# Gates of the delta rule as 16 value columns, decays from split logs, and 19-column solve weights

**Profile.** One profiled execution on the slowest core, in us unless ns is written; L12 is line 12 of the kernel. 1 busy time (PEld: TensorE's weight loads), 2 busy tenths in 40 slices (PEclk: granted clock), 3 DMA queues, 4 the chain that ended last, 5 costly groups with the idle time before them and its releaser, 6 DMA issues. The chain is left out here.

```text
span 2021.3 us, 52149 instructions
## 1 busy us (share of the span) xinstructions
PE 1769.4 (88%) x22817; PEld 1573.1 (78%) x22817; DVE 1084.5 (54%) x2346; ACT 672.3 (33%) x1389; POOL 299.6 (15%) x302
## 2 busy tenths in 40 slices
PE   5677786799999999999999999778999889777589
PEld 4466675579888999999999989566788778767468
DVE  3655555584546545545555455545534454442885
ACT  3344444432223222223223232354333333223133
POOL 0322232610000000000000000332222222100540
PEclk9788898899999999999999999788776877655579
DMA  4100000100001000000000000100000000001001
GB/s 142 50 2 1 0 0 2 65 21 22 22 1 43 1 22 21 22 22 22 22 21 22 1 1 1 34 2 2 3 4 3 3 3 4 4 4 47 1 7 44
DMA packets 9943, 36.03 MB, mean 18 GB/s; under 512 B 3056, under 2 KB 5896, under 8 KB 7176
## 3 DMA queue, kind: packets, MB, share of 16 engines
q1 hardware_dynamic: 9736, 32.96, 4.7%
HBM read 30.47 MB, written 2.49 MB: 16 GB/s over the span
## 5 line engine op out<-in xcount | busy, mean ns | idle before, releaser
L1042 ACT ACTIVATE hidden<-bank,moe_b 128x512 f32<-128x512 f32 (+1 forms) x320 | 213.3, 668 | 537.1 <-PE bank L934 526.1
L951 PE MATMUL bank<-moe_w2h,hidden_hi 128*128 128x256 f32 x1216 | 345.7, 284 | 0.0
L951 PE MATMUL bank<-moe_w2l,hidden_hi 128*128 128x256 f32 x1216 | 344.0, 283 | 0.0
L951 PE MATMUL bank<-moe_w2h,hidden_lo 128*128 128x256 f32 x1216 | 344.0, 283 | 0.0
L934 PE MATMUL bank<-x_hi,moe_w1h 128*128 128x512 f32 (+1 forms) x640 | 243.8, 381 | 2.9 <-ACT hidden L1042 2.8
L934 PE MATMUL bank<-x_lo,moe_w1h 128*128 128x512 f32 (+1 forms) x640 | 242.5, 379 | 0.0
L934 PE MATMUL bank<-x_hi,moe_w1l 128*128 128x512 f32 (+1 forms) x640 | 242.0, 378 | 0.0
L951 PEld LDWEIGHTS bank<-moe_w2h,hidden_hi 128*128 128x128 f32 x1216 | 233.1, 192 | 5.9 <-DVE residual L1076 4.3
L951 PEld LDWEIGHTS bank<-moe_w2l,hidden_hi 128*128 128x128 f32 x1216 | 233.2, 192 | 1.2
L951 PEld LDWEIGHTS bank<-moe_w2h,hidden_lo 128*128 128x128 f32 x1216 | 233.2, 192 | 0.0
L1076 DVE SCALAR_TENSOR_TENSOR residual<-bank,gates,residual 128x256 f32<-128x256 f32 x152 | 73.4, 484 | 290.4 <-PE bank L951 290.4
(11 more groups left out here) (284 smaller groups left out, 3531.5 us busy)
## 6 DMA issues: line engine op xcount, KB each, us to landing
moe_w<-in_moe_w SPq DMA_DIRECT2D x16, 1024.0 KB, 4.8
patches<-in_patches SPq DMA_DIRECT2D x8, 864.0 KB, 4.5
out<-residual SPq DMA_DIRECT2D x19, 128.0 KB, 1.7
ffn_w<-in_ffn_w SPq DMA_DIRECT2D x2, 1024.0 KB, 6.4
att_w<-in_att_w SPq DMA_DIRECT2D x1, 1536.0 KB, 5.9
delta_w<-in_delta_w SPq DMA_DIRECT2D x1, 1280.0 KB
tok_w<-in_tok_w SPq DMA_DIRECT2D x1, 768.0 KB, 4.1
delta_wvf<-in_delta_wvf SPq DMA_DIRECT2D x1, 272.0 KB
```

Of the source, the lines that this page charges most:

```text
L951: mm = nc.tensor.matmul(bank[4 + n % 3][:, 0:D], left, right, start=(i == 0), stop=(i == len(passes) - 1))
L1042: nc.scalar.activation(H[:, i % 4, 0:n], bank[i % 4][:, 0:n], ACT.Relu, bias=b1[:, x, f:f + 1]).then_inc(acted, 1)
```

**Starting point.**

| what | value |
|---|---|
| time, median of 3 | 2027.8 us (2023.66 to 2028.45) |
| the profiled execution's own time | 2023.33 us |
| its span in the profile | 2021.3 us |
| granted clock of TensorE over the span | 0.876 of full speed |
| PE (matmuls) busy | 1769.4 us, 88% |
| DVE (VectorE) busy | 1084.5 us, 54% |
| ACT (ScalarE) busy | 672.3 us, 33% |
| POOL (GpSimd) busy | 299.6 us, 15% |

**Computes.**

```python
q = silu(x @ Wq)
k = silu(x @ Wk)
v = silu(x @ Wv)
log_f = jax.nn.log_sigmoid(x @ Wf)          # Wf, Wgamma: (256, 16), one column per head
gamma = -jax.nn.sigmoid(x @ Wgamma)
k = l2norm(k.reshape(b, n, H, HD))          # H = 16 heads of HD = 16
gk = jnp.broadcast_to(log_f[..., None], (b, n, H, HD))
a = k * gamma[..., None] * jnp.exp(gk)
def step(S, inp):                           # scanned over the 38 tokens
    qt, kt, vt, at, gkt = inp
    Sp = S * jnp.exp(gkt)[..., None]
    u = jnp.einsum('bhk,bhkv->bhv', at, Sp) + vt
    S = Sp + jnp.einsum('bhk,bhv->bhkv', kt, u)
    o = jnp.einsum('bhk,bhkv->bhv', qt, S)
```

**Patch.** The gamma and f gates are no longer projected in the layout of q and k. The value product gets 16 more columns (gamma beside f), and sigmoids of both, taken with those of the values, make a scale of one number per token and head. The scores are taken with k in place of `a`, and the scale goes onto rows: the coefficient rows of the inverse, and the remainder of the solve. The logs of the decays are split in high and low parts, each multiplied in one pass, where before one fp32 matmul took them. The inverse's weights in the first and the second half of the solve have 19 columns in place of 32. The order of the work is set anew on TensorE, ScalarE and VectorE, `DECAYS` goes from 2 to 4, values have 3 buffers in place of 2, and two of five weight splits go. The arrays that the host lays out stay as they were. Shown here is the core.

```diff
-    Q, K, GAMMA, F, O = range(5)
+    Q, K, O = range(3)
     with ExitStack() as ctx:
         identr = sb(ctx, "ident_r", [P, P], F32R)
-        wh = sb(ctx, "delta_wh", [P, 5, HALVES, D], F32R)
-        wl = sb(ctx, "delta_wl", [P, 5, HALVES, D], F32R)
-        wvfh = sb(ctx, "delta_wvfh", [P, HALVES, D + HEADS], F32R)
-        wvfl = sb(ctx, "delta_wvfl", [P, HALVES, D + HEADS], F32R)
+        wh = sb(ctx, "delta_wh", [P, 3, HALVES, D], F32R)
+        wl = sb(ctx, "delta_wl", [P, 3, HALVES, D], F32R)
+        wvfh = sb(ctx, "delta_wvfh", [P, HALVES, KINDS], F32R)
+        wvfl = sb(ctx, "delta_wvfl", [P, HALVES, KINDS], F32R)
...
+                nc.vector.tensor_copy(wvf[:, :, D + HEADS:KINDS],
+                                      w[:, 2].rearrange("p k (g d) -> p k g d", d=HD)[:, :, :, 0]).then_inc(scaled, 1)
...
-                            + [(w[:, n], wh[:, n], wl[:, n]) for n in range(5)])
+                            + [(w[:, n], wh[:, i], wl[:, i]) for i, n in enumerate((0, 1, 4))])
...
-DECAYS = 2
+DECAYS = 4
+KINDS = D + 2 * HEADS
...
-    jobs = ((K, 0), (K, 1), (Q, 0), (Q, 1), (GAMMA, 0), (F, 0), (GAMMA, 1), (F, 1))
+    jobs = ((K, 0), (K, 1), (Q, 0), (Q, 1))
...
                 nc.tensor.matmul(bank[4 + b % 2][:, 0:CT], identb[:, :], spread(past[:, :], 1, HPH),
                                  start=True, stop=False)
-                nc.tensor.matmul(bank[4 + b % 2][:, 0:CT], after[:, :],
-                                 MS[:, b % 2].rearrange("p g t -> p (g t)"),
-                                 start=False, stop=True).then_inc(d_log, 1)
+                for part in range(2):
+                    mm = nc.tensor.matmul(bank[4 + b % 2][:, 0:CT], after[:, :],
+                                          MS[:, b % 2, part].rearrange("p g t -> p (g t)"),
+                                          start=False, stop=(part == 1))
+                mm.then_inc(d_log, 1)
...
+                for r in range(4):
+                    nc.tensor.matmul(psum[half(r // 2), r % 2, 0:HALF],
+                                     GZ[block_rows(r), z % 3].rearrange("p i g -> p (i g)"),
+                                     ident[block_rows(r), r * HB:r * HB + HALF], start=True, stop=True)
...
-                        mm = nc.tensor.matmul(psum[rows, j, place(lane)],
-                                              TS[rows, lane * HALF:lane * HALF + HB], vh_y[rows, lane, :],
+                        mm = nc.tensor.matmul(psum[PAD * s:PAD * s + HALF, j, place(lane)],
+                                              TS[rows, lane * HALF:(lane + 1) * HALF], vh_y[rows, lane, :],
...
-                        mm = nc.tensor.matmul(psum[rows, j, place(lane)],
-                                              TS[rows, lane * HALF:lane * HALF + HB], RX[rows, lane, :],
+                        mm = nc.tensor.matmul(psum[PAD * s + HB:PAD * s + HB + HALF, j, place(lane)],
+                                              TS[rows, lane * HALF:(lane + 1) * HALF], RX[rows, lane, :],
...
             low_part(0)
+            low_part(1)
             first_half(0)
+            project(0)
             first_half(1)
-            project(0)
-            low_part(1)
-            remainder(0)
             project(1)
             low_part(2)
-            remainder(1)
+            remainder(0)
             project(2)
             low_part(3)
-            second_half(0)
+            remainder(1)
             project(3)
             low_part(4)
+            second_half(0)
+            decay(0)
             second_half(1)
-            project(4)
-            project(5)
-            output()
-            project(6)
-            project(7)
+            decay(1)
             key_norm(0)
             key_norm(1)
-            decay(0)
-            decay(1)
+            output()
+            decay(2)
             score(0)
+            decay(3)
             inverse_out(0)
-            decay(2)
+            decay(4)
+            score(1)
+            decay(5)
             inverse_out(1)
-            decay(3)
-            score(1)
+            decay(6)
+            score(2)
+            decay(7)
             inverse_out(2)
-            decay(4)
-            decay(5)
-            score(2)
-            decay(6)
-            decay(7)
             score(3)
...
-                nc.scalar.activation(SV[:, p, :], bank[VALUE_BANKS[p]][:, 0:D], ACT.Sigmoid).then_inc(v_sig, 1)
+                nc.scalar.activation(SV[:, p, :], bank[VALUE_BANKS[p]][:, 0:KINDS], ACT.Sigmoid).then_inc(v_sig, 1)
...
             nc.scalar.preload_act_table_set("natural_log_exp_and_others")
-            a_of_first()
             for p in range(IP):
                 forget_parts(p)
             forget_logs()
             nc.scalar.preload_act_table_set("sigmoid_and_others")
-            first_back(0)
             sigmoid_values(0)
             sigmoid_values(1)
+            first_back(0)
+            sigmoid(0)
+            sigmoid_values(2)
             first_back(1)
-            sigmoid_values(2)
+            sigmoid(1)
             sigmoid_values(3)
-            sigmoid(0)
-            sigmoid(1)
             padded(0)
             sigmoid(2)
             padded(1)
             sigmoid(3)
             for i in range(len(spans)):
                 low_high(i)
+            nc.scalar.preload_act_table_set("natural_log_exp_and_others")
             solution(0)
+            decay(0)
             solution(1)
-            sigmoid(4)
-            sigmoid(5)
+            decay(1)
+            inverse_norms()
             high_out(0)
             high_out(1)
-            sigmoid(6)
-            sigmoid(7)
-            nc.scalar.preload_act_table_set("natural_log_exp_and_others")
-            inverse_norms()
-            decay(0)
-            decay(1)
+            decay(2)
+            decay(3)
             inverse_back(0)
-            decay(2)
+            decay(4)
+            decay(5)
             inverse_back(1)
-            decay(3)
+            decay(6)
+            decay(7)
             inverse_back(2)
-            for b in range(4, CB):
-                decay(b)
...
+                nc.vector.tensor_copy(AS[:, :, 0, :], psum[:, 0:2, 0:HALF]).then_inc(scale_in, 1)
+                dve.wait_ge(scale_in, 1)
+                nc.vector.tensor_tensor(AS[:, :, 1:HALF, :],
+                                        psum[:, 0:2, HALF:HALF * HALF].rearrange("p h (t s) -> p h t s", s=HALF),
+                                        spread(AS[:, :, 0, 1:HALF], 3, HALF), ALU.mult).then_inc(a_taken, 1)
...
-                                               op0=ALU.mult, op1=ALU.subtract).then_inc(lf_ready, 1)
+                                               op0=ALU.mult, op1=ALU.subtract).then_inc(lf_whole, 1)
+                dve.wait_ge(lf_whole, 1)
+                nc.vector.tensor_copy(LF[:, 0], LZ[:, 3]).then_inc(lf_hi, 1)
+                dve.wait_ge(lf_hi, 1)
+                nc.vector.tensor_tensor(LF[:, 1], LZ[:, 3], LF[:, 0].bitcast(F32), ALU.subtract).then_inc(lf_lo, 1)
+
+            def step_scale():
+                if c is None:
+                    return
+                dve.wait_ge(v_sig, IP)
+                nc.vector.scalar_tensor_tensor(
+                    out=GZ[:, c % 3], in0=SV[:, :, D + HEADS:KINDS], scalar=-1.0, in1=SV[:, :, D:D + HEADS],
+                    op0=ALU.mult, op1=ALU.mult).then_inc(scale_ready, 1)
...
-                flat = KT[:, m].rearrange("p b s -> p (b s)")
-                nc.vector.tensor_tensor(flat, flat, NK[:, m, :], ALU.mult).then_inc(k_unit, 1)
-
-            def a_of(m):
-                if nxt is None:
-                    return
-                dve.wait_ge(k_unit, m + 1)
-                dve.wait_ge(gf, m + 1)
-                nc.vector.scalar_tensor_tensor(
-                    out=QAn[:, m, :, 1, :], in0=KT[:, m], scalar=-1.0, in1=images(GM[:, m]),
-                    op0=ALU.mult, op1=ALU.mult).then_inc(qa_ready, 1)
...
+                scale = GZ[:, y % 3].rearrange("p i g -> p (i g)")
+                nc.vector.tensor_tensor(RX[:, lanes(j), :], bank[j][:, :].rearrange("p (l d) -> p l d", d=HD),
+                                        spread(scale[:, lanes(j)], 2, HD), ALU.mult).then_inc(r_scaled, 1)
+                dve.wait_ge(r_scaled, j + 1)
+                nc.vector.tensor_tensor(RX[:, lanes(j), :], RX[:, lanes(j), :], vh_y[:, lanes(j), :],
                                         ALU.add).then_inc(rx_ready, 1)
...
-            a_of_second()
-            for t in range(1, 6):
+            a_out()
+            for t in range(1, 5):
                 inverse_row(t)
             log_forget()
-            inverse_row(6)
-            with_values(0)
+            inverse_row(5)
             silu_of(0)
-            inverse_row(7)
-            with_values(1)
-            silu_of(1)
             values_of(0)
             values_of(1)
-            inverse_row(8)
-            silu_of(2)
+            silu_of(1)
             values_of(2)
             values_of(3)
```

(95 more changed lines are left out.)

45 lines of the change are left out of this document (15 added, 30 removed).

**Effect.** Faster: a run takes 1.7% less time than it did.

| | before | after |
|---|---|---|
| median | 2027.22 us (2023.66 to 2028.45) | 1991.78 us (1989.77 to 1994.04) |
| ratio after / before | | 0.9828, 95% interval 0.981 to 0.9847 |
| granted clock over the span | 0.876 | 0.857 |

The change gains 35 us, half of the 72 forecast, and the time lies above the stated range. The granted clock of TensorE went down and not up. The gain lies in the delta stages: in the two traces they take 548.0 us before (1304.7 to 1852.7 us, and not about 1320 to 1790 as said above) and 516.1 us after. Eight chunks are projected and eight are solved, but only five of the eleven stages do both; these five full stages gave 25.6 us of the 31.9.

The account below looks back on a forecast made before the run. TensorE was taken to pace the delta stages, VectorE closing the tail. Gains 40 + 5 + 15 + 3 + 8 + 8 less 12 gave 67 us, 72 with the clock, off 2028: 1956 us, 8 in 10 between 1926 and 1984.

Parts of the forecast that it names:

- TensorE's clock: Over the kernel: a less dense TensorE gets a higher clock, a little back, taking the 67 us saved to 72.
- TensorE sets the pace: all four projections on the path: Delta stages: 192 matmuls of four projections leave TensorE's path, 27 to 48 us, taken as 40, plus 5 for hand-offs.
- the 7.6 us that VectorE was to save there by not making a: Tail behind the output products: making a from k and the gates leaves VectorE, 7.6 us, counted as 8 in the sum.
- Inverse weights of 19 columns for 32 give 15 + 3 us: Solve loops on TensorE: sixteen second halves at about 2.5 us for 3.60 give 15 us, the first half about 3.
- The earlier place of the decays smooths the tail: Stage tail: decay products as two one-pass matmuls and placed earlier save some 8 us; two ahead of the output cost 4.
- GpSimd's doubled steps are hidden: Decay steps double from 804 ns, first four beside or before outputs; rival: they pace the tail, 2035 us, slower 0.03.
- Added work costs 12 us: Delta stages: value columns 2, scale rows and later a copy 4, remainder multiply 2, two decay products ahead of output 4.

**Why the prediction was right in direction and wrong in size.**

The kernel became 35 us faster, 1991.78 for 2027.22 us (ratio 0.9828, 0.981 to 0.9847); 72 us were forecast. The main cause of the shortfall is that the four gate projections taken off TensorE were worth 16 us and not 45: from the first score product on VectorE paces a stage (its inverse rows cut short there brought 24 us), and with TensorE's work cut the traces show a lower granted clock behind it (0.54 for 0.92). What the gain is made of, each from a run that undoes or redoes one part:

| part | forecast | measured |
|---|---|---|
| four gate projections leave TensorE | 45 us gained | 16 gained (put back: 16 slower) |
| weights of 19 columns | 18 gained | 16 gained (32 columns again: 16 slower) |
| key norms and two decay products ahead of the outputs | part of 8 gained, 4 lost | 23 gained (back to the old place: 23 slower) |
| logs split in two parts | part of the 8 gained | 7 lost (whole logs again: 7 faster) |
| TensorE's clock | 5 gained | no gain seen: mean granted clock 0.857 for 0.876 |

The four measured parts sum to 48 us (16 + 16 + 23 - 7), 13 more than the whole. Parts that share a path do not simply add, and the larger step from coefficient rows to inverse, the extra multiplication in the remainder and row 13 of the inverse, now behind the outputs, were not isolated.

A stage opens with coefficient rows and values, then come the projections and the solve, the output products, and behind them the scores, which are products of q and k. Five of the eleven delta stages both project a chunk and solve one. Their means, from TensorE's timelines, show where each part acts (us, and the mean granted clock of the second stretch):

| kernel | stage start to output products | outputs to first score | clock there | first score to stage end |
|---|---|---|---|---|
| before | 37.8 | 9.6 | 0.92 | 16.8 |
| before, four gate projections cut to one pass | 35.5 | 11.1 | 0.54 | 17.0 |
| changed | 33.8 | 6.7 | 0.80 | 18.5 |
| changed, four projections put back | 36.1 | 6.9 | 0.93 | 18.7 |
| changed, norms and two decays behind the outputs again | 32.4 | 11.8 | 0.56 | 18.6 |
| changed, whole logs | 35.0 | 6.5 | 0.90 | 17.0 |
| changed, rows 13 to 18 of the inverse cut to a corner | 34.2 | 6.5 | 0.85 | 15.2 |

**"TensorE sets the pace: all four projections on the path" failed, and this is the main cause of the shortfall.** The prediction let TensorE pace the whole stage. The 192 matmuls were priced at 40 us, and 5 for hand-offs. Put back into the changed kernel with nobody reading them they cost 16 us (ratio 0.9905). Cut to one pass of six in the kernel before, 160 matmuls for which the prediction's pace gives 33 us, they brought 7 us (ratio 0.9967); the pair behind the output products alone 5, the pair ahead alone 9. Put back, the pair ahead of the outputs made the way to them 2.3 us longer, for 3.0 at the slower pace. The pair behind left the way from the outputs to the first score nearly as it was, 6.9 us for 6.7, where it has 1.7 us of matmuls at the faster pace and 3.0 at the slower; the clock was higher there, 0.93 for 0.80. Some 14 us came in the five full stages and 3 us in the three that project and solve nothing. Two things take the rest, and their shares are not separated.

First, VectorE paces the stage from the first score on. That stretch took 16.8 us before and 17.0 us with all four projections cut short; with VectorE's rows 13 to 18 of the inverse cut to a corner, about 6 us a stage, it fell from 18.5 to 15.2 us and the changed kernel by 24 us to 1966.76, though TensorE and GpSimd did as much as before. Ahead of the first score VectorE has inverse rows of its own beside TensorE's work. Of the 7.6 us that VectorE was to save there by not making a, little is seen: from the low parts of the outputs, VectorE's first work behind them, to its last instruction it was 19.8 us in one stage before and 19.4 after, for row 13 of the inverse moved in (1.0 us) and two multiplications were held up (1.4 us, below; before, one was held up by 0.5 us). Behind the first score the changed kernel even lost time, 18.5 us a stage for 16.8. The prediction said that VectorE closes the tail and still charged TensorE's work there in full.

Second, the clock. With all four cut short, the way to the outputs shrank by 2.3 us a stage, and the way from there to the first score grew by 1.5 us with ten matmuls fewer on it, at a mean granted clock of 0.54 for 0.92. In one stage the key norms behind the outputs took 2.36 us for 1.52 and a decay product 1.22 us for 0.68: they came while the granted clock was still at half of full speed (1.2 GHz), where in the kernel before it was back at full (2.4 GHz). The mean over the span fell with them, 0.863 for 0.876. That link was seen in the traces; no run held the clock fixed. The prediction expected the opposite, that a less dense TensorE is granted more. In the trace before, stretches of 40 us with PE busy for 37.6 us were granted 0.62 and such with 32.5 us 0.87; but at the lower clock the same matmuls keep PE busy for longer, so these rows could not tell cause from effect. The Trainium skill's page "TensorE: Matmul & The Clock Gate", section "What's actually happening", has it that activity lifts the throttle and that the throttled state is the default. That a lighter kernel was granted less fits this; but these stretches of four microseconds of the kernel before, with PE busy throughout, were granted 0.50, the lower of the two levels; there page and trace differ, and the measurement decides (stretch, its length, busy us and instructions of PE, PEld, DVE, ACT and POOL, granted clock, DMA share, GB/s):

```profile
1613.00:1617.00 4.00, 4.00 (x136) 3.66 (x135) 1.43 (x5) 1.11 (x3) 1.59 (x3) 0.50 0.01 4
1617.00:1621.00 4.00, 4.00 (x108) 3.69 (x108) 3.51 (x11) 1.11 (x3) 1.27 (x2) 0.50 0.03 6
```

**"Inverse weights of 19 columns for 32 give 15 + 3 us" was right in size, with some luck.** It was read from two loops of one trace, 3.60 us for 32 columns against about 2.5 us for 19. Sixteen times that difference is 17.6 us, and not 15; the loop in question then took 2.32 us, which makes 20 us. With 32 columns put back the changed kernel became 16 us slower: a full stage grew by 2.5 us, which is what two such loops cost, and the three stages that solve and project nothing only by 0.8 us in the mean. That 18 stands near 16 is in part chance.

**"The earlier place of the decays smooths the tail" was right and far too small.** The key norms and the first decay products now stand ahead of the output products. It was priced with two other effects at 8 us, less 4 us for what now stands ahead of the outputs. With the norms and the first two decays put back behind the outputs the changed kernel took 2012.15 us, 23 us more; from the output products to the first score the mean full stage then took 11.8 us for 6.7. Part of that may be the clock, 0.56 there for 0.80, and no run separates it from the place. Ahead of the outputs they fill TensorE's wait for ScalarE's copy of the solution, and start GpSimd's next steps early; behind them they stand in front of the first score.

**"GpSimd's doubled steps are hidden" failed, by 7 us.** With the logs of the decays whole again, and GpSimd's steps at their old size, the changed kernel took 1982.7 us, and the stretch from the first score to the stage's end 17.0 us for 18.5. That run also takes the split off VectorE and the second pass off TensorE. The steps did not pace the tail by their own length; they held up VectorE, which does. Timelines of VectorE and GpSimd in one stage of the changed kernel:

```profile
1614.14 1.01 DVE L1832 TENSOR_TENSOR normed_tiles<-a_rows,inverse 128x450 f32<-128x450 f32 x1
...
1616.50 1.70 DVE L1832 TENSOR_TENSOR normed_tiles<-a_rows,inverse 128x512 f32<-128x512 f32 x1
```

```profile
1613.46 1.21 POOL L2004 TENSOR_TENSOR decay_steps<-log_f_parts,from_here 128x608 fp32r<-128x608 f32 x1 [0.98 <-PE bank L1509]
1616.40 1.25 POOL L2004 TENSOR_TENSOR decay_steps<-log_f_parts,from_here 128x608 fp32r<-128x608 f32 x1 [1.73 <-PE bank L1509]
```

The second multiplication starts 0.1 us behind a step and ends 0.55 us after that step does: it took 1.70 us where the undisturbed one takes 0.69. The Trainium skill, page "SBUF — State Buffer", section "SBUF: two separate sides", says that a GpSimd operation that reads SBUF and a VectorE operation with both inputs in SBUF take one port pair as an exclusive lock, so that the later one waits for the whole instruction. This trace agrees: the multiplication took 1264 ns in the mean with the doubled steps and 686 ns with the single ones, and here it ends 0.55 us behind the step, near its own 0.69 us. Single-pass products saved TensorE little: at the full clock two passes took 0.55 us where the fp32 product took 0.68, but of the 40 pairs in the five full stages 20 ran at the lower clock, 0.89 us each, where before all 40 ran at the full clock.

**"Added work costs 12 us"** was not taken apart, beyond what is said above.

**What to carry to other kernels.**

Before pricing what leaves the busiest engine, cut the stage at its waits and ask at each cut which engine ends last; a term inside another engine's shadow is worth its excess alone, here 16 us for 45, the clock's part included. Where one engine waits for a hand-back in the middle of a stage, independent work of the next chain put there can be worth more than work removed: moving the key norms and two decays gave 23 us, the clock's part again included. Price an operation of GpSimd by the operations of VectorE that it meets, not by its own length.

**What the runs showed of the hardware.**

- In four cases less of TensorE's work came with a lower mean granted clock over the span: 0.876 before, 0.868 with either pair of gate projections cut short, 0.863 with all four, 0.857 after the change. It is no rule: with the wider weights put back into the changed kernel the mean stayed at 0.857, and with work taken from VectorE alone, or with whole logs, it rose to 0.872.
- In the middle of the 256 small output products of a stage TensorE stood still for 1 to 2.5 us with no wait that the profile shows ("issue": 0.96 us in the stage above, 1.85 us in the kernel before). With late norms such gaps were longer: 14.0 us in five stages for 9.1 in the changed kernel and 10.6 in the kernel before. Their cause was not tried.
